# An LSTM layer of 128 steps: the input projection accumulated in each step's own PSUM bank, and each step cut into two halves of the units

**Profile.** The page is one execution under the profiler, slowest core; times in us unless marked ns, Lnnn a source line. Parts: engine busy times, 40 slices in busy tenths (PEclk is TensorE's granted clock), DMA queues, the critical chain, the costliest instruction groups (busy, mean ns, idle before and its releaser), DMA issues.

```text
span 765.3 us, 21434 instructions
## 1 busy us (share of the span) xinstructions
PE 721.9 (94%) x7974; PEld 321.6 (42%) x7974; DVE 483.9 (63%) x1466; ACT 320.8 (42%) x724; POOL 75.8 (10%) x138
## 2 busy tenths in 40 slices
PE   1659999999999999999999999999999999999985
PEld 0224444444444444444444444444444444444432
DVE  7996665656666666656665666566666666665543
ACT  1863443444344344443434343443434343433332
POOL 1000010101010100101010101010101011010101
PEclk9989999999999999999999999999999999999999
DMA  8932333333333333333333333333333333323220
GB/s 288 219 77 70 91 83 81 76 79 86 88 91 85 82 76 78 79 93 82 93 82 78 78 77 85 89 89 89 79 79 78 78 92 82 96 71 79 66 51 15
DMA packets 69508, 67.55 MB, mean 88 GB/s; under 512 B 15185, under 2 KB 47953, under 8 KB 68465
## 3 DMA queue, kind: packets, MB, share of 16 engines
q1 hardware_dynamic: 69490, 67.31, 35.8%
HBM read 25.24 MB, written 8.39 MB: 44 GB/s over the span
## 4 chain that ended last, share of the span: by engine, by line
PE 89%; DVE 6%; issue 4%; ACT 1%; DMA 0%; SPq 0%; POOL 0%; POOLq 0%; DVEq 0%
PE gates L619 45%; PE xp L636 43%; PE trp L659 2%; DVE wh_part L436 1%; DVE w_max L402 1%; ACT if_act L349 0%; DVE xw L494 0%; DMA h_in<-in_cond_dram 0%; DVE hT L522 0%; ACT tc L356 0%; DVE x_max L458 0%; DVE c L512 0%; DVE h_part L518 0%; DVE fc L506 0%; DVE x_part L470 0%
## 5 line engine op out<-in xcount | busy, mean ns | idle before, releaser
L636 PE MATMUL xp<-wx_part,xT 128*128 128x512 f16 x1536 | 358.2, 384 | 10.4 <-DVE xw L494 8.3
L619 PE MATMUL gates<-wh_part,hT 128*32 128x512 f16 x6144 | 355.0, 380 | 6.2 <-DVE hT L522 5.2
L636 PEld LDWEIGHTS xp<-wx_part,xT 128*128 128x128 f16 x1536 | 141.3, 99 | 218.6 <-issue 67.4
L619 PEld LDWEIGHTS gates<-wh_part,hT 128*32 128x32 f16 x6144 | 152.4, 96 | 162.5 <-DVE hT L522 9.5
L349 ACT ACTIVATE if_act<-gates,gate_unscale 128x256 f32<-128x256 f32 x128 | 60.6, 473 | 311.1 <-PE gates L619 308.3
L506 DVE TENSOR_TENSOR fc<-if_act,c 128x128 f32<-128x128 f32 x128 | 37.4, 292 | 192.4 <-ACT if_act L349 192.4
L292 POOL TENSOR_TENSOR out_buf<-h,x_res 128x128 f32<-128x128 f32 x128 | 71.6, 559 | 649.2 <-DVE h L526 649.2
L341 ACT ACTIVATE gates<-seeds,seed_scale 128x512 f32<-128x512 f32 x127 | 86.1, 678 | 34.5 <-DMA seeds<-xw 34.5
L494 DVE SCALAR_TENSOR_TENSOR xw<-xp,xw_scale,bias_all 128x512 f32<-128x512 f32 x128 | 92.0, 720 | 7.2 <-DVE xw_scale L486 7.1
L518 DVE SCALAR_TENSOR_TENSOR h_part<-tc,o_act 128x128 f16<-128x128 f32 x127 | 37.0, 291 | 47.7 <-ACT tc L356 47.7
L356 ACT ACTIVATE tc<-c 128x128 f32<-128x128 f32 x128 | 39.6, 309 | 54.5 <-DVE c L512 54.5
(11 more groups left out here) (52 smaller groups left out, 188.9 us busy)
## 6 DMA issues: line engine op xcount, KB each, us to landing
seeds<-xw SPq DMA_DIRECT2D x512, 64.0 KB, 2.0
x_in<-in_x_dram SPq DMA_DIRECT2D x128, 64.0 KB, 1.9
x_res<-in_x_dram SPq DMA_DIRECT2D x128, 64.0 KB, 2.0
out_dram<-out_buf SPq DMA_DIRECT2D x128, 64.0 KB, 1.7
wx_raw<-in_L_cond_Wx_dram SPq DMA_DIRECT2D x4, 1024.0 KB, 8.7
wh_raw<-in_L_cond_Wh_dram SPq DMA_DIRECT2D x16, 256.0 KB, 17.5
h_in<-in_cond_dram SPq DMA_DIRECT2D x1, 64.0 KB, 1.9
h_units<-h_part SPq DMA_DIRECT2D x4, 16.0 KB, 11.6
```

What stands on the lines that cost most here:

```text
L619: last = nc.tensor.matmul(bank[Q * j:Q * j + Q, :], hT[:, half, a, m, :], wh_part[:, w, m, j, :], start=start and (a, w, m) == (HI, HI, 0) ...
L636: last = nc.tensor.matmul(xp[j % 2][:, :], xT[:, n % 2, a, k, :], wx_part[:, w, k, j, :], start=(a, w, k) == (HI, HI, 0), stop=(a, w, k) = ...
```

**Starting point.**

| | us |
|---|---|
| time, median of 3 runs (lowest to highest) | 766.72 (766.67 to 766.78) |
| the profiled execution's own span | 765.3 |
| TensorE matmul busy | 721.9 (94%) |
| TensorE weight load busy | 321.6 (42%) |
| VectorE busy | 483.9 (63%) |
| ScalarE busy | 320.8 (42%) |
| GpSimd busy | 75.8 (10%) |

**Task.**

```python
# x (32, 128, 512), h0 (32, 512), Wx and Wh (512, 2048), b (2048); all float32
xW = jnp.einsum('ntd,dg->ntg', x, Wx) + b
def step(carry, xw_t):
    prev_h, prev_c = carry
    a = xw_t + prev_h @ Wh
    i = jax.nn.sigmoid(a[:, :Hdim])
    f = jax.nn.sigmoid(a[:, Hdim:2 * Hdim])
    o = jax.nn.sigmoid(a[:, 2 * Hdim:3 * Hdim])
    g = jnp.tanh(a[:, 3 * Hdim:])
    next_c = f * prev_c + i * g
    next_h = o * jnp.tanh(next_c)
    return ((next_h, next_c), next_h)
_, hs = jax.lax.scan(step, (h0, jnp.zeros_like(h0)), jnp.swapaxes(xW, 0, 1))
return x + jnp.swapaxes(hs, 0, 1)
```

**Modification.** The blocks of four steps, the TensorE transposes, the bank of the projection, its copy and its DMA go. x is loaded in the layout of the steps, in chunks of eight steps, turned by VectorE and split by ScalarE (high) and VectorE (low). The projection of step s is made by 128x32 matmuls directly in the bank of step s, seven steps ahead, after ScalarE wrote the scaled bias there. The units are halved: each half has its own bank, matmuls of 256 columns (64 units of four gates), and its own sequence of activations, cell update and transposed h. The core of the diff:

```diff
-TB = 4
-RING = 8
-BANKS = 4
-AHEAD_PRODUCT = 6
+M = 4
+CH = 8
+BODY = 2 * CH
+HALVES = 2
+BANKS = 8
+AHEAD = 7
...
+        def bank(s, f):
+            slot = (s // ROUND) % HALVES
+            return gates[:, (s % ROUND) * HALVES + f, HC * slot:HC * slot + HC]
...
# ScalarE
-                act.activation(gates[s % BANKS][:, :], seeds[:, n % 2, r, :], ACT.Copy,
-                               scale=seed_scale[:, :]).then_inc(seeded, 1)
+                    act.wait_ge(o_ready, HALVES * (step_of(i, s) - CH + 1))
+                    act.activation(banks(s), bias_units[:, :, :], ACT.Copy,
+                                   scale=seed_scale[:, k % 2:k % 2 + 1]).then_inc(seeded, 1)
...
+                for f in range(HALVES):
+                    act.wait_ge(gates_done, HALVES * now + f + 1)
+                    act.activation(if_act[:, u, f, :, :].rearrange("p a c -> p (a c)"),
+                                   bank(s, f)[:, 0:2 * CW], ACT.Sigmoid, scale=back).then_inc(if_ready, 1)
+                    act.activation(g_act[:, u, f, :], bank(s, f)[:, 3 * CW:4 * CW], ACT.Tanh,
+                                   scale=back).then_inc(g_ready, 1)
+                    act.activation(o_act[:, u, f, :], bank(s, f)[:, 2 * CW:3 * CW], ACT.Sigmoid,
+                                   scale=back).then_inc(o_ready, 1)
+                    act.wait_ge(c_ready, HALVES * now + f + 1)
+                    act.activation(tc[:, u, f, :], c[:, u, f, :], ACT.Tanh).then_inc(tc_ready, 1)
+                seed(i, s + CH)
+                if r in (4, 5):
+                    x_hi(i, k + 2, r - 4)
...
# VectorE
+                if r < 2:
+                    x_max_half(i, k + 2, r)
+                if r == 1:
+                    step_scales(i, k + 1)
+                if r in (2, 3):
+                    x_turn_half(i, k + 2, r - 2)
+                if r == 3:
+                    x_scales(i, k + 2)
+                if r in (5, 6):
+                    x_lo(i, k + 2, r - 5)
...
# TensorE
+            def moving(part, a, m, j, f):
+                return part[:, a, m, j, :].rearrange("p (g f c) -> p f g c", g=G, f=HALVES)[:, f, :, :]
+
+            def x_product(s, f, a, b, m):
+                for j in range(J):
+                    to = bank(s, f)[Q * j:Q * j + Q, :]
+                    last = nc.tensor.matmul(
+                        to, x_part[:, s // CH % 2, a, s % CH, m, :], moving(wx_part, b, m, j, f),
+                        start=False, stop=False, skip_group_check=True)
+                return last
...
+            def x_half(i, s, f):
+                k, r = s // CH, s % CH
+                now = step_of(i, s)
+                if f == 0 and (not known(i) or now >= CH):
+                    pe.wait_ge(seeded, now - CH + 1)
+                if f == 0 and r % HB == 0:
+                    pe.wait_ge(x_lo_ready, 2 * chunk_of(i, k) + r // HB + 1)
+                for a, b in ((HI, HI), (HI, LO), (LO, HI)):
+                    for m in range(M):
+                        last = x_product(s, f, a, b, m)
...
+            def recurrent(i, s):
+                now = step_of(i, s)
+                for f in range(HALVES):
+                    for g in range(HALVES):
+                        if f == 0:
+                            pe.wait_ge(hT_hi_ready, HALVES * now + g + 1)
+                        for b in (HI, LO):
+                            for m in range(MH * g, MH * g + MH):
+                                h_product(s, f, HI, b, m)
+                    if f == 0:
+                        pe.wait_ge(hT_lo_ready, now + 1)
+                    for m in range(M):
+                        last = h_product(s, f, LO, HI, m, stop=m == M - 1)
+                    last.then_inc(gates_done, 1)
...
             def step(i, s):
-                product(i, *divmod(s + AHEAD_PRODUCT, J))
...
+                    recurrent(i, s)
+                for f in range(HALVES):
+                    x_half(i, s + AHEAD, f)
```

More of the change, by code:

```diff
@@ L52, in lstm_kernel @@
     G = wx.shape[1] // H
-    K = D // P
     J = H // P
-    M = P // Q
     GC = G * P
[L57 to L64, removed]
+    CW = P // HALVES
+    HC = G * CW
+    ROUND = BANKS // HALVES
+    MH = M // HALVES
+    HB = CH // 2
+    NCH = T // CH
+    LAST = T // BODY - 1
+    assert B == Q and D == H and J == 4 and G == 4 and T % BODY == 0
+    x_units = x.rearrange("b (n t) (j c) -> n j b t c", t=CH, j=J)
+    out_units = out.rearrange("b (n t) (j c) -> n j b t c", t=CH, j=J)
+    wx_rows = wx.rearrange("(j m x) n -> m j x n", m=M, x=Q)
     wh_rows = wh.rearrange("(j m x) n -> m j x n", m=M, x=Q)
+    h0_rows = h0.rearrange("b (j c) -> j b c", j=J)
+    bias_rows = bias.rearrange("(g j f c) -> j f g c", g=G, j=J, f=HALVES)
     ctx = ExitStack()
@@ L131, in lstm_kernel @@
         hT = sb("hT", [P, 2, 2, M, B], F16)
[L132 to L143, removed]
+        x_res = sb("x_res", [P, 2, CH, P], F32)
@@ L144, in lstm_kernel @@
+        out_buf = sb("out_buf", [P, 2, CH, P], F32)
+        zeros = sb("zeros", [P, GC], F16)
+        gates = ctx.enter_context(nc.psum_tensor("gates", [P, BANKS, GC], F32))
+        wx_in = [sem(f"wx_in{m}") for m in range(M)]
+        wh_in = [sem(f"wh_in{m}") for m in range(M)]
         h0_loaded = sem("h0_loaded")
-        h0_moved = sem("h0_moved")
-        x_in_loaded = [sem(f"x_in_loaded{n}") for n in range(2)]
+        bias_loaded = sem("bias_loaded")
+        x_raw_loaded = [sem(f"x_raw_loaded{n}") for n in range(2)]
@@ L214, in move_seeds, with load_x @@
[L214 to L235, removed]
+            def load_x(i, k):
+                for j in range(J):
+                    sp.dma_start(x_raw[Q * j:Q * j + Q, k % 2, :, :],
+                                 x_units[chunk_of(i, k), j, :, :, :]).then_inc(x_raw_loaded[k % 2], 16)
@@ new lines, in load_residual, with load_weights, chunk_dmas @@
+            def load_residual(i, k):
+                for j in range(J):
+                    sp.dma_start(x_res[Q * j:Q * j + Q, k % 2, :, :],
+                                 x_units[chunk_of(i, k), j, :, :, :]).then_inc(x_res_loaded[k % 2], 16)
+            def load_weights(raw, rows, m, signal):
+                for j in range(J):
+                    sp.dma_start(raw[Q * j:Q * j + Q, m, :], rows[m, j, :, :]).then_inc(signal[m], 16)
+            def chunk_dmas(i, k):
+                if has_chunk(i, k + 4):
+                    sp.wait_ge(x_turned, chunk_of(i, k) + 3)
+                    load_x(i, k + 4)
+                parts = 2 if known(i) and chunk_of(i, k) == NCH - 1 else 1
+                for r in range(parts):
+                    a, b = CH * r // parts, CH * (r + 1) // parts
+                    sp.wait_ge(out_ready, H_FREE + CH * chunk_of(i, k) + b)
+                    for j in range(J):
+                        sp.dma_start(out_units[chunk_of(i, k), j, :, a:b, :],
+                                     out_buf[Q * j:Q * j + Q, k % 2, a:b, :]).then_inc(out_stored[k % 2], 16)
+                if has_chunk(i, k + 2):
+                    load_residual(i, k + 2)
@@ L237, in _ @@
             for n in range(2):
                 sp.sem_inc(out_stored[n], OUT_FREE)
+            load_weights(wx_raw, wx_rows, 0, wx_in)
+            load_weights(wx_raw, wx_rows, 1, wx_in)
             load_x(0, 0)
[L240 to L243, removed]
@@ L244, in _ @@
-            load_x(0, 1)
[L245 to L254, removed]
-                sp.dma_start(h0_rel_all[Q * j:Q * j + Q, :], h0_rel[:, :]).then_inc(h0_moved, 16)
+            load_weights(wx_raw, wx_rows, 2, wx_in)
@@ new lines, in _ @@
+            load_weights(wx_raw, wx_rows, 3, wx_in)
+            for j in range(J):
+                sp.dma_start(h0_in[Q * j:Q * j + Q, :], h0_rows[j, :, :]).then_inc(h0_loaded, 16)
+            for m in range(M):
+                load_weights(wh_raw, wh_rows, m, wh_in)
+            for j in range(J):
+                for f in range(HALVES):
+                    sp.dma_start(bias_units[Q * j:Q * j + Q, f, :].rearrange("p (g c) -> p g c", g=G),
+                                 bias_rows[j, f, :, :].partition_broadcast(Q)).then_inc(bias_loaded, 16)
@@ L256, in _ @@
+            load_x(0, 1)
             load_residual(0, 0)
             load_residual(0, 1)
-            for n in range(AHEAD_PRODUCT):
-                move_seeds(0, *divmod(n, J))
-            with sp.Fori(0, LOOPS) as i:
-                for n in range(2):
-                    block_dmas(i, n)
-            for n in range(NBLK - 2 * LOOPS):
-                block_dmas(LOOPS, n)
+            for k in range(2, 4):
+                sp.wait_ge(x_turned, k - 1)
+                load_x(0, k)
+            for k in range(2):
+                chunk_dmas(0, k)
@@ L265, in _ @@
+            with sp.Fori(1, LAST - 1) as i:
+                for k in range(2):
+                    chunk_dmas(i, k)
+            for n in (LAST - 1, LAST):
+                for k in range(2):
+                    chunk_dmas(n, k)
             for n in range(2):
```

(291 more changed lines are left out.)

562 lines of the change are left out of this document (231 added, 331 removed).

**Forecast.** The prediction took TensorE's matmul passes to bound the steady steps: 62 us to the first gates, 111 steps at 5.3 (588), the last 16 at 4.9 (78) and 4 for the last stores gave 732 us, range 700 to 785.

**Effect.** Run time went up by 9.6%.

| | us |
|---|---|
| time before, median of 4 runs beside the change | 766.75 |
| time after, median of 4 runs (lowest to highest) | 841.92 (837.09 to 843.07) |
| ratio, 95% interval | 1.0964 (1.0934 to 1.0995) |
| span of the profiled execution after | 840.4 |

The change makes the kernel 9.6% slower; 732 us, and 700 to 785, had been predicted. From the page after: busy time and instruction count of each engine, the queue that brings instructions (packets, MB, share of 16 engines), and the two groups of matmuls (busy, mean ns, idle before and its cause). They answer to the earlier trace rows.

What follows compares the result with a forecast made beforehand.

Steps and rivals of the forecast that it cites:

- TensorE's passes set the step: Steady steps: 48 passes of 256 columns at 0.109 us make 5.2 us; 5.3 with some loss at VectorE's split of x.
- a pass of 256 columns takes half of the 0.217 us of 512: TensorE's matmuls in a step: a 512-column pass takes 0.217 us, so one of 256 columns was put at 0.109 us.
- 192 matmuls a step take the place of 62: TensorE's steps: many more, shorter matmuls, 192 a step against 62, listed as added work without a time of their own.
- the sum: Whole kernel: 62 us to first gates, 588 for 111 steps, 78 for the last 16, 4 for last stores: 732 us.
- both chains in series take 4.8 us: Gate chains of both halves: about 2 us each, about 4.8 with the low part, below 5.2; last 16 steps at 4.9.
- the first gates come at 62 us: Start of the kernel: first gates at 61.05 us before the change, taken as 62 for the new start.
- The way to the slower side: TensorE's issue: four 128x32 matmuls with loads can't go each 0.109 us; at 0.125, 6.0 a step, about 810 us; slower 0.19.

**Why the prediction of a faster kernel was wrong.**

The prediction was 732 us, the result 841.92. The main cause of the 75 us over the kernel before is the supply of TensorE's instructions: the engine waits for them in the straight run, and at each of the five jumps back in its loop of 16 steps. Four forms of the changed kernel show it, with the units in two halves or in one part, and TensorE's loop kept or written out in full, in us:

| | TensorE's loop of 16 steps | written out |
|---|---|---|
| two halves, 384 matmuls and loads a step | 841.92 | 794.54 |
| one part, 192 a step | 808.85 | 765.65 |

TensorE's waits for nothing that the profile shows come to 53.6 us before its matmuls in the first of these forms, and to 0.2 in the last. With both taken away the kernel stands where the kernel before stands (766.76 beside it, ratio 0.9988, 0.9974 to 1.0001). Keeping the loop costs 43 to 47 us, and the halves 29 to 33.

Point by point:

- **That TensorE's passes set the step, and that a pass of 256 columns takes half of the 0.217 us of 512.** The size was right: where nothing stalls, 24 passes take 2.62 to 2.63 us, 0.109 to 0.110 each. That they would set the step was the step that failed. Instructions come in packets of 256, about 3.8 us apart, and a step of 384 would use them faster than that. With half of the columns left out and the same instructions, the kernel still took 823.36 us, and the mean step outside of the jumps 5.73 in place of 5.81, though TensorE's busy time fell from 727.2 to 465.7 us. With one part per step and two repeated weight loads beside each matmul, the count was 384 again and the kernel took 832.9 us against 808.85.
- **That 192 matmuls a step take the place of 62 was written down and given no price.** The trace before shows why there was none to see: with 62 matmuls a step its loop of eight steps has 8 x 124 = 992 matmuls and loads, and its instruction queue brought 12 packets in all, none of them between 101 and 683 us. So that loop asked for nothing while it went round, and no row showed what a longer one asks. The loop after has 16 x 384 = 6,144 and is brought anew each time round, with 145 packets between 150 and 700 us; with one part per step it has 3,072, and 86 packets. The Trainium skill, page "Runtime: NRT & Kernel Launch", section "Instruction fetch mechanics", states that TensorE's instruction memory holds 2,048 instructions and is refilled in blocks of 256; the three traces agree, with 992 held and 3,072 and 6,144 brought anew. The same section states that a taken branch to a target outside of the current window of two pages stalls until the target is fetched; the jumps of the longer loops agree, but the loop of 992, longer than two blocks of 256, went round without new packets. The section also calls the fetch hidden, as instructions are issued more slowly than they are filled in; here the measurement decides against it: with the loop written out, so without a jump, 384 instructions a step took 794.54 us and 192 took 765.65.
- **The jump was not in the sum at all.** In the changed kernel five steps take 10.8 to 12.3 us, the others 5.78 (median). With TensorE's loop alone written out the time falls by 47 us. That is more than the 29 of the five long steps: ten of the 202 packets are no longer brought, and the median step falls to 5.49 us as well.
- **That both chains in series take 4.8 us, below TensorE's 5.2.** Too short: in the last steps, where projections are thinned out and the chain binds, steps repeat each 5.29 us, and TensorE waits for the transposed h in each (rows below), not 4.9. That is above the 5.24 of TensorE's shortest step, so there was no slack of 0.4 us under the passes. With one part per step the chain hides too, at 5.34 us a step.

```profile
765.51 1.48 PE L616 MATMUL gates<-wx_part,x_part 128*32 128x256 f16 x48
...
767.84 0.62 PE L624 MATMUL gates<-wh_part,hT 128*32 128x256 f16 x16 [0.41 <-DVE hT L490]
769.05 1.93 PE L624 MATMUL gates<-wh_part,hT 128*32 128x256 f16 x64 [0.58 <-DVE hT L503]
770.80 1.48 PE L616 MATMUL gates<-wx_part,x_part 128*32 128x256 f16 x48
```

- **That the first gates come at 62 us.** They came at 73.7 after, 61.05 before. A part of it is the same cause: the projections of the first seven steps end late, VectorE waits 4.35 us for them and only then makes the low part of the recurrent weights. With one part per step the first gates come at 69.3, and with the repeated loads beside it, where only the count differs, at 76.3. Where the other 8 us between 61.05 and 69.3 go, no run took apart.

VectorE in the timeline after, at the start:

```profile
59.24 1.42 DVE L461 SCALAR_TENSOR_TENSOR gates<-gates,first_ratio,bias_first 128x512 f32<-128x512 f32 x2 [4.35 <-PE gates L616]
...
62.49 10.68 DVE L384 SCALAR_TENSOR_TENSOR wh_part<-wh_raw,wh_scale,wh_part 128x512 f16<-128x512 f32 x16
```

- **The way to the slower side** was named as passes that can't follow each 0.109 us, with 810 us. The direction came out, and the size in part, but by luck: the mechanism is another, as passes do follow so until the instructions run out.

The sum by the trace: first product of the steps at 73.6 us; 112 steps in 679.7 (at 5.3 they would be 593.6); 87.0 to the end; together 840.4 with the rounding. Of the 86.1 us over, the five long steps make 58.2 - 5 x 5.78 = 29.3, the rest is shorter stalls and waits.

Open: a packet's own transfer takes 1.1 us (median), yet the next starts 3.7 to 3.8 us after it. Whether one request at a time, the other transfers or something else sets that distance was not tried. Nor was a form with halves whose instructions suffice, so what two chains alone are worth is not known. Of the seven steps between 81 us and the first stall, five take 5.24 to 5.36 us, against 5.34 with one part; two take 5.97 and 6.16, where TensorE waited for the low part of h. Why a jump costs more with one part per step (8.2 to 9.1 us) than with halves (5.0 to 6.5) is open too.

**What to carry to other kernels.**

Count TensorE's instructions as a resource of their own: matmuls and weight loads per step, and per loop body, against the queue of instructions on the page; here one instruction each 14.5 to 15 ns was all that arrived in the forms with 384 a step, looped or written out. Cutting a matmul in two doubles the count at the same columns, so a cut like the halves needs passes long enough, or a loop body short enough to be held; whether a shorter body would have saved it here was not tried. "Issue" gaps 256 instructions apart, or a multiple of that, are the mark of it. When a change removes work but multiplies instructions, price the supply before the chain.

**What the runs showed of the hardware that was not expected.**

- Instructions reach TensorE in packets of 16,384 bytes, 3.70 to 3.83 us apart (median) in the four kernels with 384 instructions a step, which used them as fast as they came, while the packet's own transfer takes 1.1 us.
- A jump back in a loop of 16 steps lengthens its step by 8.2 to 9.1 us with 192 matmuls and loads a step: 6.71 us of waiting, and then a stretch at a granted clock of 0.50, the lower of the two levels. The engine had stood still before the clock fell. With 384 a step it is 5.0 to 6.5 us.
- Four 128x32 matmuls of 256 columns side by side, each with its own weight load, follow the last four after 0.109 to 0.110 us, half of the 0.217 of 512 columns.
